# Entry of two deformable-sampling rounds in a float32 metaformer kernel: finer steps for the first image, points later, normalised maps counted by halves

**Profiler page.** How to read it: one execution, slowest core, us unless ns; L and a number is a source line. 1 busy time by engine, 2 the same in 40 slices (tenths; PEclk the granted TensorE clock), 3 DMA queues, 4 the chain that set the end, 5 groups by cost and what they waited for, 6 DMA issues and landing times.

```text
span 437.1 us, 9881 instructions
## 1 busy us (share of the span) xinstructions
PE 384.5 (88%) x3978; PEld 260.9 (60%) x3978; DVE 346.4 (79%) x673; ACT 286.5 (66%) x500; POOL 165.9 (38%) x154
## 2 busy tenths in 40 slices
PE   6988989989898897999988888989879889899887
PEld 5856842222236755666667666666659686555575
DVE  3878788899983477999998778999996676899541
ACT  4755286999926567888761678787821537898471
POOL 6000500000000048899995348999982050000000
PEclk9999999999999999999999999999999999899999
DMA  8200040000015000000000000000000000000000
GB/s 295 121 3 1 0 94 1 0 1 1 1 35 229 1 1 1 2 1 3 1 0 1 2 1 1 2 1 1 2 2 0 1 0 2 2 1 1 1 2 26
DMA packets 1630, 9.30 MB, mean 21 GB/s; under 512 B 208, under 2 KB 976, under 8 KB 1104
## 3 DMA queue, kind: packets, MB, share of 16 engines
q1 hardware_dynamic: 1440, 8.59, 5.6%
q10 hardware_dynamic: 144, 0.07, 0.1%
HBM read 7.40 MB, written 0.26 MB: 18 GB/s over the span
## 4 chain that ended last, share of the span: by engine, by line
DVE 27%; PE 25%; ACT 10%; issue 6%; POOL 2%; DVEq 0%; ACTq 0%; POOLq 0%
DVE SMT L931 7%; PE bank L1375 6%; DVE PRD L912 6%; DVE wb L912 6%; PE bank L1055 4%; ACT RINGS L629 4%; PE bank L1513 2%; PE bank L1493 2%; DVE SMT L923 2%; DVE XN L696 1%; ACT RINGS L646 1%; PE bank L1358 1%; POOL RINGS L377 1%; ACT RINGS L564 1%; PE bank L1198 1%
## 5 line engine op out<-in xcount | busy, mean ns | idle before, releaser
L1375 PE MATMUL bank<-VB,RINGS 64*128 64x144 f32 x1152 | 95.5, 299 | 18.0 <-DVE wb L912 7.3
L1375 PEld LDWEIGHTS bank<-VB,RINGS 64*128 64x128 f32 x1152 | 76.3, 186 | 43.6 <-issue 19.6
L345 POOL TENSOR_TENSOR HY<-OM,cst 128x324 f32<-128x324 f32 x32 | 23.2, 748 | 114.2 <-DVE LXA L898 114.2
L1055 PE MATMUL bank<-cst 128*128 128x128 f32 x446 | 60.1, 283 | 0.0
L1055 PEld LDWEIGHTS bank<-cst 128*128 128x128 f32 x446 | 55.4, 196 | 3.0 <-issue 2.5
L564 ACT ACTIVATE RINGS<-bank,cst 128x768 f32<-128x768 f32 x48 | 42.8, 891 | 17.4 <-PE bank L1358 17.3
L912 DVE TENSOR_TENSOR PRD<-bank,HY 128x864 f32<-128x864 f32 x48 | 50.3, 1051 | 4.7 <-PE bank L1375 4.2
L912 DVE TENSOR_TENSOR wb<-bank,HY 128x864 f32<-128x864 f32 x48 | 50.4, 1050 | 4.0 <-PE bank L1375 3.4
L567 ACT ACTIVATE RINGS<-RINGS,cst 128x768 f32<-128x768 f32 x48 | 44.9, 936 | 1.6
L1306 PE MATMUL bank<-RINGS,cst 128*32 128x512 f32 x336 | 40.7, 594 | 5.6 <-DVE RINGS L841 2.0
L518 ACT ACTIVATE RINGS<-PRD,wb 128x2048 f32<-128x2048 f32 (+1 forms) x21 | 39.4, 1919 | 5.3 <-PE bank L1306 4.2
(11 more groups left out here) (261 smaller groups left out, 709.8 us busy)
## 6 DMA issues: line engine op xcount, KB each, us to landing
wd<-in_wd SPq DMA_DIRECT2D x1, 2793.0 KB, 9.6
wb<-in_wb SPq DMA_DIRECT2D x1, 2112.0 KB, 10.0
wc<-in_wc SPq DMA_DIRECT2D x1, 1027.0 KB, 12.2
cst<-in_cst SPq DMA_DIRECT2D x1, 766.0 KB, 5.4
PRD<-PRD SPq DMA_DIRECT2D x1, 324.0 KB, 3.5
PRD<-PRD SPq DMA_DIRECT2D x1, 323.9 KB, 6.0
PRD<-PRD SPq DMA_DIRECT2D x1, 323.8 KB, 6.4
XC<-in_x SPq DMA_DIRECT2D x2, 128.0 KB, 2.3
```

What stands on the lines that cost most here:

```text
L1055: pe.matmul(bk[:, 0:P], ident, ident, start=True, stop=True)
L1375: ins = pe.matmul(view(bank[q % 2 * 2 + gp], k3 * NR, [[3 * NR, 2 * CG], [1, NR]]), view(HX, b % 2 * HXN + (3 * t + k3) * NPIX + half * P, ...
```

**Starting point.**

| | before |
|---|---|
| median of three runs | 439.18 us |
| the profiled execution's own time | 438.85 us |
| its span | 437.1 us |
| PE matmul busy | 384.5 us (88%) |
| DVE busy | 346.4 us (79%) |
| ACT busy | 286.5 us (66%) |
| POOL busy | 165.9 us (38%) |
| granted TensorE clock, mean | 0.996 |
| chain that ended last: DVE, PE, ACT, issue, POOL | 27%, 25%, 10%, 6%, 2% |

**Task.**

```python
x = x + L0_conv(_ln_c(x))    # 7x7 local attention
t = t + L0_ffn(_ln_t(t))     # 8 experts, top 2 of each token
x = x + L1_conv(_ln_c(x))    # 3x3 adder convolution
t = t + L1_ffn(_ln_t(t))     # 16 experts, each chooses its 8 tokens
x = x + L2_conv(_ln_c(x))    # deformable convolution, twice
t = t + L2_ffn(_ln_t(t))     # top 2 again
x = x + L3_conv(_ln_c(x))    # attention with a relative position
t = t + L3_ffn(_ln_t(t))     # expert choice again

def _ln_c(v, eps=1e-06):
    m = jnp.mean(v, axis=1, keepdims=True)
    s = jnp.var(v, axis=1, keepdims=True)
    return (v - m) / jnp.sqrt(s + eps)

def _dcnv4(t, H, W, Wv, bv, Wom, bom, Wo):      # G = 4 groups, K = 9 points
    value = (t @ Wv + bv).reshape(N, H, W, G, Cg)
    om = (t @ Wom + bom).reshape(N, H, W, G, 3 * K)
    offset = om[..., :2 * K].reshape(N, H, W, G, K, 2)
    mask = om[..., 2 * K:]
...
    loc_y = ys + ky + offset[..., 1]
    loc_x = xs + kx + offset[..., 0]
    sampled = _bilinear_gather(value, loc_y, loc_x)
    out = (sampled * mask[..., None]).sum(axis=4)
    return out.reshape(N, L, C) @ Wo

def L2_conv(x):      # shortened
    y = jax.nn.relu(_bn(_dcnv4(x)))
    y = _bn(_dcnv4(y))
    return jnp.einsum('nchw,oc->nohw', y + shortcut, Wc)
```

**Change tried.**

- POOL's subtraction of the rows, ACT's row hat and POOL's mask are done for image 0 of each round in three steps, a trio of points at a time; the counts of the semaphores follow by the new function `rowed`. ACT makes a trio's row hat and then its column hat, three times, and then takes up image 1's points and rows.
- On PE the points of image 1 are turned after the third product instead of the first.
- DVE makes the points of images 4 to 7 in two parts, after the fourth and after the sixth sample, instead of in one after the second.
- xnc_ready is raised after each half. The top-2 routing, the expert choice and the first deformable round wait for the half that they use next; the top-2 routing's bias matmul waits for none. The fifth normalisation uses PSUM bank 3 instead of 5.

```diff
 ACT_KEYS = (2, 1)
-NORM_BANKS = (7, 3, 1, 5, 5, 5, 1, 5)
+NORM_BANKS = (7, 3, 1, 5, 3, 5, 1, 5)
 FILL_BN = 6
...
+        def rowed(i, t=2):
+            return (B + 2) * (i // B) + (t + 1 if i % B == 0 else i % B + 3)
         t_done, lxt_ready, sel_done, abs_done, hat_ready, dy_ready, hy_abs, hy_ready, hym_ready, prod_done, prod_used = (
...
-            by_trio = lambda t, col: view(t, col, [[NR, 3], [3 * NR, 3 * G], [1, NR]])
-            by_point = lambda t, n: view(t, n * KG, [[3 * G, 3], [1, 3 * G], [0, NR]])
-            def rows_off(turn, b):
+            def by_trio(t, col, trio):
+                return view(t, col + (trio or 0) * 3 * G * NR, [[NR, 3], [3 * NR, 3 * G if trio is None else G], [1, NR]])
+            def by_point(t, n, trio):
+                return view(t, n * KG + (trio or 0) * G, [[3 * G, 3], [1, 3 * G if trio is None else G], [0, NR]])
+            def rows_off(turn, b, trio=None):
...
                 for half in range(2):
-                    ins = pool.tensor_tensor(by_trio(HY, (b % 2 * 2 + half) * HYN), by_point(LY, 2 * b + half),
-                                             view(cst, CST["yg"], [[0, 3], [0, 3 * G], [1, NR]]), ALU.subtract)
+                    ins = pool.tensor_tensor(by_trio(HY, (b % 2 * 2 + half) * HYN, trio), by_point(LY, 2 * b + half, trio),
+                                             view(cst, CST["yg"], [[0, 3], [0, 3 * G if trio is None else G], [1, NR]]),
+                                             ALU.subtract)
                 ins.then_inc(dy_ready, 1)
-            def masked(turn, b):
-                pool.wait_ge(hy_ready, B * turn + b + 1)
+            def masked(turn, b, trio=None):
+                pool.wait_ge(hy_ready, rowed(B * turn + b, 2 if trio is None else trio))
                 for half in range(2):
-                    hy = by_trio(HY, (b % 2 * 2 + half) * HYN)
-                    ins = pool.tensor_tensor(hy, hy, by_point(MM, 2 * b + half), ALU.mult)
+                    hy = by_trio(HY, (b % 2 * 2 + half) * HYN, trio)
+                    ins = pool.tensor_tensor(hy, hy, by_point(MM, 2 * b + half, trio), ALU.mult)
                 ins.then_inc(hym_ready, 1)
...
             for turn in range(2):
-                rows_off(turn, 0)
-                masked(turn, 0)
+                for trio in range(3):
+                    rows_off(turn, 0, trio)
+                masked(turn, 0, 0)
+                masked(turn, 0, 1)
+                rows_off(turn, 1)
+                masked(turn, 0, 2)
                 for b in range(B):
-                    if b + 1 < B:
+                    if 0 < b < B - 1:
                         rows_off(turn, b + 1)
...
                     act.wait_ge(xn_turned, turned(n, bh))
-                    ins = act.activation(XNC[:, bh * NPIX:(bh + 1) * NPIX],
-                                         bank[NORM_BANKS[n] if bh else 0][:, 0:NPIX], ACT.Copy)
-                ins.then_inc(xnc_ready, 1)
+                    act.activation(XNC[:, bh * NPIX:(bh + 1) * NPIX],
+                                   bank[NORM_BANKS[n] if bh else 0][:, 0:NPIX], ACT.Copy).then_inc(xnc_ready, 1)
                 if then is not None:
...
-            def rows_hat(i):
-                hy = view(HY, i % 2 * 2 * HYN, [[1, 2 * HYN]])
-                act.wait_ge(dy_ready, i + 1)
+            def rows_hat(i, trio=None):
+                if trio is None:
+                    hy, n = view(HY, i % 2 * 2 * HYN, [[1, 2 * HYN]]), rowed(i)
+                else:
+                    hy, n = view(HY, i % 2 * 2 * HYN + trio * 3 * G * NR, [[HYN, 2], [1, 3 * G * NR]]), rowed(i, trio)
+                act.wait_ge(dy_ready, n)
                 act.activation(hy, hy, ACT.Abs).then_inc(hy_abs, 1)
-                act.wait_ge(hy_abs, i + 1)
+                act.wait_ge(hy_abs, n)
                 act.activation(hy, hy, ACT.Relu, scale=-1.0, bias=cv("one", 1)).then_inc(hy_ready, 1)
...
                         points_out(i)
-                        rows_hat(i)
+                        for t in range(3):
+                            rows_hat(i, t)
+                            hats(i, t)
+                        points_out(i + 1)
+                        rows_hat(i + 1)
+                        continue
                     hats(i, 0)
...
                     hats(i, 2)
-                    if b == 0:
-                        rows_hat(i + 1)
                 for bh in range(NBH):
...
             act.wait_ge(wc_s, 16)
-            deform(0, XNC, xnc_ready, (4, 4))
+            deform(0, XNC, xnc_ready, (7, 8))
             deform(1, YC, dc_ready, (1, 2))
...
-            def points(b, count):
+            def points(b, count, first=True, last=True):
...
                 lxa = [view(LXA, b * 2 * LXW + a, [[32, n // 12], [NA, 12]]) for a in range(NA)]
-                link(dve.tensor_scalar(flat(AM), flat(LY), 8.0, None, ALU.is_ge))
-                dve.scalar_tensor_tensor(lxa[0], twelves(AM), BIG, twelves(LX), ALU.mult, ALU.add)
+                if first:
+                    link(dve.tensor_scalar(flat(AM), flat(LY), 8.0, None, ALU.is_ge))
+                    dve.scalar_tensor_tensor(lxa[0], twelves(AM), BIG, twelves(LX), ALU.mult, ALU.add)
+                if not last:
+                    return
                 link(dve.scalar_tensor_tensor(flat(LY), flat(AM), -7.0, flat(LY), ALU.mult, ALU.add))
...
                 q = IMQ * i + 2 * t + half
-                dve.wait_ge(hym_ready, i + 1)
+                dve.wait_ge(hym_ready, rowed(i, t))
                 after(dve, smp_ready, i - 1)
...
                             sums(i - 1, *PIECES[u])
-                        if b == 0 and u == 1:
-                            points(B4, B4)
+                        if b == 0 and u == 3:
+                            points(B4, B4, last=False)
+                        if b == 0 and u == 5:
+                            points(B4, B4, first=False)
                         if b == 1 and u == 0:
...
             def project(turn, t, at, banks, spare_bank):
-                pe.wait_ge(xnc_ready, {0: 1, 1: 6}[turn])
+                pe.wait_ge(xnc_ready, {0: 2, 1: 12}[turn])
                 pe.matmul(banks[0][:, :], w_(t, at["k"]), XNC[:, :], start=True, stop=True).then_inc(k_done, 1)
...
             def top2(turn, w, at, nx):
-                pe.wait_ge(xnc_ready, nx)
                 ones = view(cst, CST["one"], [[0, P]], n=1)
...
                 for g in range(4):
+                    pe.wait_ge(xnc_ready, 2 * nx - 1 + g // 2)
                     ins = pe.matmul(bank[1][:, g * 32:g * 32 + 32], XNC[:, g * P:(g + 1) * P], w_(w, at["r"], 32),
...
             def expert_choice(turn, w, at, nx):
-                pe.wait_ge(xnc_ready, nx)
                 for bk, done in ((bank[1], ec_logits), (bank[3], ec_twice)):
                     for bh in range(NBH):
+                        pe.wait_ge(xnc_ready, 2 * nx - 1 + bh)
                         ins = pe.matmul(bk[:, 0:NPIX], w_(w, at["gw"] + bh * P), XNC[:, bh * NPIX:(bh + 1) * NPIX],
...
                 def offsets(bk, b, count, half):
-                    if turn and b == B4:
-                        pe.wait_ge(dc_ready, 2)
+                    if b == B4:
+                        pe.wait_ge(*((dc_ready, 2) if turn else (xnc_ready, 8)))
                     g = 2 * (b // B4) + half
...
                 spread_at.update({2 * k - 5: k for k in range(6, 3 * B)})
-                points_at = {0: 1}
+                points_at = {2: 1}
                 points_at.update({IMQ * b - 8: b for b in range(2, B)})
...
-            pe.wait_ge(xnc_ready, 4)
+            pe.wait_ge(xnc_ready, 7)
             deform(0, XNC)
```

**Forecast.** DVE was taken to set the pace around the change; 1.5 us from the rounds, 1.6 from hand-overs and 0.5 from the first entry sum to 3.6 us, from 439.2 to 435.6; predicted 435.8 us, between 433.9 and 438.3.

**Effect.** Run time went up by 0.73%.

The changed kernel took 442.72 us (median of seven runs, 442.22 to 444.25) against 439.36 us (437.82 to 440.61) for the kernel before: 1.0073 times the time before, 95% interval 1.0041 to 1.0105. The forecast was 435.8 us; the change made the kernel slower. The profiled execution after took 444.2 us.

What follows compares the result with a forecast made beforehand.

Steps and rivals of the forecast that it cites:

- the rows of image 0 in thirds: Deformable round's entry: POOL gives up its first third after about 0.5 us, so ACT's first column pass starts 1.3 us sooner.
- PE's first product: Round entry on PE: it also waits for the last offsets from DVE, so it gains only 0.2 us over 159.08.
- Samples 2 to 5 of image 0: DVE samples after the first product: up to 1 us sooner, as later images' points no longer follow the second sample.
- The points of images 4 to 7: DVE's points, about 1.9 us, now split; the second part, about 1.2 us, stands before image 1's first sample.
- DVE's second value eviction: DVE in the first round, at 171.59 before: should start near 170.8, with 0.75 us remaining per round.
- From the second value eviction on the order is the old one: Rest of each round: order unchanged, so 0.75 us remains per round, 1.5 us for two.
- Counting by halves: Norms' hand-over to PE: 0.4 us at each of four, 1.6 us together, plus 0.5 us at the first deformable round's entry.
- Both rounds together: The two deformable rounds: 0.75 us gained in each, 1.5 us for two.
- Extra semaphores and short instructions: Added semaphore counts and shorter instructions: no cost seen on the path.
- The way named as the strongest to no gain: Image 1's rows and column passes on ACT arrive no sooner: only about 0.8 us left, 438.4 us; no separate chance given.

**Why the prediction was wrong.**

The forecast was 435.8 us, a gain; the changed kernel took 442.72 us against 439.36, 1.0073 (1.0041 to 1.0105) of the time before. The main cause of the measured outcome is contention between DVE and POOL. The change moved DVE's points of images 4 to 7 from a place where POOL was idle for 5.06 us to places where POOL adds and masks without pause. The five DVE instructions then took 5.36 us instead of 1.98. With only this move undone the changed kernel took 434.83 us, 0.9879 (0.9827 to 0.9932) of the kernel before; with only this move made, the kernel before became 1.0163 (1.0106 to 1.0219) times as long. With the points left where the change puts them but POOL kept quiet beside them (its additions for image 0 cut to 8 columns, its next row subtraction held back), the five took 1.98 us again and the time was 435.04 us.

The Trainium skill, page "SBUF — State Buffer", section "Who interferes with whom", says that DVE and GpSimd (POOL) share one pair of ports under an exclusive lock, which a DVE instruction needs in a two-port mode (tensor_scalar can enter one) or, against a GpSimd instruction that reads SBUF, with two SBUF inputs. The traces agree on the four kinds of instruction that the rounds put beside POOL: tensor_scalar (0.30 us alone) and scalar_tensor_tensor with two SBUF inputs (0.46 us alone) stretched to between 0.90 and 1.23 in the new places, while the samples, tensor_tensor with one input in PSUM, stayed at 1.05 us and the sums over rows, tensor_reduce on one SBUF input, at 0.59 us beside a busy POOL.

Point by point:

- With the rows of image 0 in thirds, it said, ACT's first column pass comes 1.3 us sooner, but PE's first product only 0.2 us, as it waits for the last offsets. Counted from DVE's first offsets eviction (its first copy of a round's offsets out of PSUM), the column pass came 1.23 us sooner, as forecast. The first product came 0.17 us later in the first round and 0.33 us sooner in the second. Contention again: POOL's short subtractions and masks reached over DVE's points of images 1 to 3, 1.95 us instead of 1.69, and in the second round the kernel before had one of these instructions at 0.95 us instead of 0.39, beside POOL's mask; with the thirds it no longer met the mask.
- Samples 2 to 5 of image 0 were to come up to 1 us sooner. By the same measure the third and fourth came 1.7 and 1.3 us sooner (10.41 and 11.71 us against 12.08 and 13.04), but the fifth 0.2 us later, as the first two of the moved instructions stood before it with 1.95 us instead of 0.76.
- The points of images 4 to 7 were priced at about 1.9 us in their new places too. This step failed. It took the duration that they had beside an idle POOL and moved it to a stretch where POOL's row in the profile was full. They cost 3.4 us more. DVE's second value eviction (the copy of the values VB out of PSUM that image 1's products wait for) came 2.1 and 1.6 us later in the two rounds, where 0.75 us sooner was forecast. A sign of it stood in the trace of the kernel before: the 0.95 us just named.
- From the second value eviction on the order is the old one, so the forecast took the difference there as that of the whole round. This failed as well, for it missed a second cost. The late eviction made PE idle 3.63 us instead of 0.88; behind it the granted clock was 0.66 over 5 us, between its levels of 2.4 and 1.2 GHz, and a product took 1.43 us instead of 1.00. With 14 calls of matmuls that nobody reads put into the gap, the clock stayed at 1.00 behind it and each round was 1.55 us shorter, 440.89 us in all. The page "TensorE: Matmul & The Clock Gate" of the Trainium skill, in its part on the HAM clock gate, has the same two levels, the lower one after idle time; the traces agree, with 1.00 ahead of the gap and, where only the points were moved, 0.50 behind it.
- Counting by halves was to give 0.4 us at each of four hand-overs and 0.5 us at the first round's entry, 2.1 us. Right within the noise: with the halves alone in the kernel before the time fell to 0.9935 (0.9910 to 0.9960), 2.9 us (1.8 to 4.0).
- Both rounds together were to gain 1.5 us from the rest. With the points in their new places and POOL kept quiet, the second value eviction came 0.94 and 1.44 us sooner than in the kernel before, so it was POOL's work that turned the gain into a loss; how much of it a kernel could have with POOL's additions whole is open. With the points at their old place, the thirds and PE's later turn of image 1's points gave 0.8 us by the traces of the rounds.
- Extra semaphores and short instructions were to cost nothing on the path. The short instructions did cost: POOL's subtraction of image 0's rows in six took 2.02 us instead of 1.45, and in the first round what it reached over on DVE put the last offsets back by 0.28 us. A cost of the semaphores was not seen.
- The way named as the strongest to no gain (image 1's rows and column passes come no sooner) ended in 438.4 us and was not what happened; there was no way among those named in which an instruction changes its own duration.

The account by the rounds: from the first offsets eviction to the end of the products the changed kernel needs 84.62 us in the first round, with the points put back 80.81, so the move costs 3.8 us. Of these, 21.40 - 19.15 = 2.25 us stand at the second value eviction and about 1.55 us are the clock's; the second round is the same (3.8 us, 2.2 us of it by the eviction). That makes 7.6 us; 434.83 us plus 7.6 is 442.4, measured 442.72, though the two were not run side by side.

Two things stay open. Whether the order in which the port is given could be steered, so that DVE's five pass between two additions, was not tried. And the profiled executions differ by up to about 2 us in the stages ahead of the first round and have isolated falls of the clock (the one after had 0.84 from 30 to 40 us, the one before 0.83 from 370 to 380 us), which no run explains.

**What to carry to other kernels.**

On this chip, tensor_scalar on SBUF and scalar_tensor_tensor with two SBUF inputs have one duration on DVE beside an idle POOL and another beside a busy one; a tensor_tensor with an input in PSUM and a tensor_reduce kept theirs. Before an instruction of the first two kinds is moved into a gap of DVE, look at POOL's row of the new place, and price it by POOL's instructions there: here the move turned 1.98 us into 5.36. An unchanged instruction that is longer in one place of the old trace than in another (0.95 us against 0.39) is the sign to look for. And a wait that leaves PE idle for some microseconds is paid twice where PE is next on the path: here 2.2 us of delay brought 1.55 us more through the clock.

**What the runs showed of the hardware that had not been expected.**

- Instructions of DVE that follow one another wait each anew: the five, in two groups, each lasted 0.90 to 1.23 us, as if POOL had taken the port again between any two of them. The wait is shown as busy time of DVE, not as idle time, and no view of waits names POOL.
- POOL pays as well, but less: two masks 1.76 us instead of 1.47, two half additions 2.46 instead of 2.17.
- Who starts first seems to decide: in the kernel before, the same instruction took 0.39 us when it started 0.02 us ahead of POOL's mask and 0.95 us when it started 0.05 us behind it.
- The fall of the clock was the same in both rounds of the changed kernel (0.66 over the 5 us behind the gap). With only the points moved in the kernel before it was deeper in the first round (0.50) behind a gap of the same 3.63 us, so the length of the gap alone does not say how much is lost.
